# A GNN layer on one core: residuals and biases put into PSUM banks ahead of the products, powers of several blocks joined, edge rows normalised on VectorE

**Profiler page.** One profiled execution on the slowest core, in us unless ns is written; L12 is line 12 of the kernel. 1 busy time (PEld: TensorE's weight loads), 2 busy tenths in 40 slices (PEclk: granted clock), 3 DMA queues, 4 the chain that ended last, 5 costly groups with the idle time before them and its releaser, 6 DMA issues. The chain is left out here.

```text
span 1097.5 us, 22877 instructions
## 1 busy us (share of the span) xinstructions
PE 1016.6 (93%) x6778; PEld 877.5 (80%) x6876; DVE 939.4 (86%) x3077; ACT 958.8 (87%) x2354; POOL 909.4 (83%) x649
## 2 busy tenths in 40 slices
PE   2247999999999999999999999999999999999998
PEld 1135888888888888888888888888888888878887
DVE  6568979999999989989989989989989989988642
ACT  1357989999999999999999999999999999989773
POOL 5679888899999899999899999989999999876720
PEclk9657999999999999999999999999999999999999
DMA  7777789655555555555554554554555554433211
GB/s 232 214 208 209 225 299 321 165 142 133 118 140 131 126 135 131 128 134 131 133 134 120 135 140 114 138 138 111 143 135 112 142 134 120 127 79 90 57 55 39
DMA packets 110163, 156.87 MB, mean 143 GB/s; under 512 B 24531, under 2 KB 50303, under 8 KB 110030
## 3 DMA queue, kind: packets, MB, share of 16 engines
q1 hardware_dynamic: 70054, 128.99, 37.9%
q0 software_dynamic: 37760, 25.66, 16.4%
q10 hardware_dynamic: 2216, 0.66, 0.3%
HBM read 90.61 MB, written 64.61 MB: 141 GB/s over the span
## 5 line engine op out<-in xcount | busy, mean ns | idle before, releaser
L433 POOL DMA_INDIRECT aggr_sums<-e_merged,e_index x196 | 331.3, 1690 | 68.2 <-issue 42.3
L934 PEld LDWEIGHTS p_out<-wf,n_act 128*128 128x128 f32 x3136 | 365.5, 192 | 3.6
L934 PE MATMUL p_out<-wf,n_act 128*128 128x128 f32 x3136 | 365.9, 275 | 0.1
L503 ACT ACTIVATE n_act<-p_f,bf1e_col 128x512 f32<-128x512 f32 x392 | 268.8, 686 | 47.7 <-PE p_f L890 47.5
L422 POOL DMA_INDIRECT e_x<-in_x,e_cols x196 | 231.3, 1180 | 50.1 <-issue 48.3
L890 PE MATMUL p_f<-n_z2T_high,wf_low 128*128 128x512 f32 x392 | 202.1, 515 | 7.8 <-ACT n_act L503 7.0
L494 ACT ACTIVATE n_z<-n_relu,n_shift,n_rstd 128x128 f32<-128x128 f32 x392 | 161.3, 485 | 26.9 <-DVE n_shift L682 26.9
L461 POOL TENSOR_TENSOR n_rstd<-n_var,minus_half 128x8 f32<-128x8 f32 x98 | 174.5, 1780 | 5.9 <-DVE n_var L703 3.6
L469 POOL TENSOR_TENSOR n_rstd<-n_var,minus_half 128x4 f32<-128x4 f32 x98 | 144.9, 1479 | 35.1 <-DVE n_var L835 35.0
L531 ACT ACTIVATE n_h<-n_relu,n_rstd 128x128 f32<-128x128 f32 x392 | 158.3, 406 | 0.0
L890 PE MATMUL p_f<-n_z2T_low,wf_high 128*128 128x512 f32 x392 | 155.2, 396 | 0.0
(11 more groups left out here) (95 smaller groups left out, 1742.5 us busy)
## 6 DMA issues: line engine op xcount, KB each, us to landing
n_x<-in_x SPq DMA_DIRECT2D x97, 256.0 KB, 2.7
n_aggr<-aggr_sums SPq DMA_DIRECT2D x97, 256.0 KB
out_dram<-n_out SPq DMA_DIRECT2D x97, 256.0 KB, 4.4
aggr_sums<-zeros SPq DMA_DIRECT2D x13, 1024.0 KB, 6.2
e_dst<-in_dst_rows SPq DMA_DIRECT2D x49, 256.0 KB, 4.2
e_attr<-in_attr SPq DMA_DIRECT2D x48, 256.0 KB, 3.2
aggr_sums<-zeros SPq DMA_DIRECT2D x6, 2048.0 KB, 9.0
e_x<-in_x,e_cols POOLq DMA_INDIRECT x196
```

Of the source, the lines that this page charges most:

```text
L433: nc.gpsimd.indirect_dma_start(out=aggr, out_offset=bass.IndirectOffsetOnAxis(ap=e_index[0:r, s, j:j + 1], axis=0), in_=e_merged[0:r, s, j ...
L503: nc.scalar.activation(n_act[:, k, :, 0:b.rows], p_f[k % 2][:, :, 0:b.rows], ACT.Gelu, bias=bf1e_col[:, k:k + 1]).then_inc(s_act, 1)
L934: last = nc.tensor.matmul(p_out[0:b.rows, j, :], n_act[:, k, j, 0:b.rows], wf2[:, k, :], start=False, stop=(k == KF - 1), skip_group_check ...
```

**Timings so far.**

| engine | busy us | share of the span | instructions |
|---|---|---|---|
| TensorE matmul (PE) | 1016.6 | 93% | 6778 |
| TensorE weight load (PEld) | 877.5 | 80% | 6876 |
| VectorE (DVE) | 939.4 | 86% | 3077 |
| ScalarE (ACT) | 958.8 | 87% | 2354 |
| GpSimd (POOL) | 909.4 | 83% | 649 |

**Computes.**

```python
h  = relu((x - mean(x)) / sqrt(var(x) + 1e-5))              # rows of x
xn = layernorm(h, g1, b1)
msg  = relu(xn[src] + edge_attr)
aggr = segment_sum(msg, dst, num_segments=N)
t  = (1 + eps_gin) * xn + aggr
h2 = h + relu(t @ Wg1 + bg1) @ Wg2 + bg2
f  = gelu(layernorm(h2, g2, b2) @ Wf1 + bf1) @ Wf2 + bf2     # exact gelu
out = x + h2 + f
```

**Patch.**

- The seed of the bank `p_gout` is no longer a bias matmul: ScalarE writes the normalised residual `h` into the bank (`seed_gout`), and TensorE's products add to it. VectorE adds the bias when it reads the bank. The buffer `n_h` goes.
- The seed of `p_out` is written by VectorE: `n_x2 + n_x`; the bias is again added at the reading. The buffer `n_x2b` goes, as do the bf16 parts of the biases.
- GpSimd's powers of one step, 8 columns for a new block, 4 for the second norm of a block three steps older, and 4 for an edge chunk in every second step, become one instruction of 12 or 16 columns.
- ScalarE's normalisation of edge rows and VectorE's shift for it go; VectorE subtracts the mean and multiplies by `g1` ahead of the power (four quarter passes), and multiplies by the power and adds the attributes behind it (four more).
- The preparation of parameters stands behind the first half chunk in the program, without the bias parts; two matmuls on finite data open the two seeded banks.
- Each zeroing DMA covers half the rows, and one is issued per step. Rings of 6 and 3 buffers become 8 and 4. TensorE's order of two stages is swapped.

```diff
-NODE_TURN = 6
+NODE_TURN = 8
...
-        e_x, e_attr, e_relu, e_z, e_attrb, e_sum, e_msg, e_merged = (
-            sb(f"e_{n}", [P, 3, J, D]) for n in ("x", "attr", "relu", "z", "attrb", "sum", "msg", "merged"))
+        e_x, e_attr, e_relu, e_zg, e_attrb, e_sum, e_msg, e_merged = (
+            sb(f"e_{n}", [P, 3, J, D]) for n in ("x", "attr", "relu", "zg", "attrb", "sum", "msg", "merged"))
...
-        n_x, n_h, n_x2b = (sb(f"n_{n}", [P, 6, J, D]) for n in ("x", "h", "x2b"))
-        n_aggr, n_relu, n_x2 = (sb(f"n_{n}", [P, 3, J, D]) for n in ("aggr", "relu", "x2"))
+        n_x = sb("n_x", [P, 8, J, D])
+        n_aggr, n_relu, n_x2 = (sb(f"n_{n}", [P, 4, J, D]) for n in ("aggr", "relu", "x2"))
-        n_var = sb("n_var", [P, 6, 2, J])
-        n_rstd = sb("n_rstd", [P, 6, 2, J])
-        n_var2 = sb("n_var2", [P, 6, J])
-        n_shift, n_rstd2 = (sb(f"n_{n}", [P, 6, J]) for n in ("shift", "rstd2"))
+        n_var = sb("n_var", [P, 8, 4, J])
+        n_rstd = sb("n_rstd", [P, 8, 4, J])
...
+        def bias_of(which, rows):
+
+            return bias_row[0:rows, which].unsqueeze(1).to_broadcast([rows, J, D])
+
+        def after_three(b):
+
+            return (b.k + 3) % 8
+
+        FIRST_JOINED = 4
+
+        def joined(c, apart):
+
+            return not apart and c.k >= FIRST_JOINED
+
+        def block_beside(c):
+
+            return 2 * c.k - 2 * LEAD + 1
...
-            def zero_parts_begun(t):
-
-                return 2 if t < 0 else min(len(ZERO_PARTS), 3 + t)
-
-            def set_to_zero(parts):
-
-                for part in parts:
+            def zero_halves_begun(t):
+
+                return 4 if t < 0 else min(2 * len(ZERO_PARTS), 6 + t)
+
+            def set_to_zero(halves):
+
+                for half in halves:
+                    part, second = half // 2, half % 2
                     lo, hi = ZERO_PARTS[part]
+                    lo, hi = (lo, (lo + hi) // 2) if second else ((lo + hi) // 2, hi)
...
+            def power(r, s, lo, hi):
+
+                return nc.gpsimd.tensor_tensor(n_rstd[0:r, s, lo:hi], n_var[0:r, s, lo:hi],
+                                               minus_half[0:r, 0:(hi - lo) * J].rearrange("p (a j) -> p a j", j=J),
+                                               ALU.pow)
...
             def step(node, edge, halves, apart):
-                if (b := node(1)) is not None:
-                    r, s = b.rows, b.slot(6)
+                b, ending = node(1), node(4)
+                together = b is not None and ending is not None and b.rows == ending.rows
+                if b is not None:
                     pool.wait_ge(s_nvar, b.at + 1)
-                    nc.gpsimd.tensor_tensor(n_rstd[0:r, s], n_var[0:r, s],
-                                            minus_half[0:r].rearrange("p (a j) -> p a j", j=J),
-                                            ALU.pow).then_inc(s_nrstd, 1)
+                    if together:
+                        pool.wait_ge(s_var2, ending.at + 1)
+                    c = edge(2) if 0 in halves else None
+                    with_chunk = c is not None and joined(c, apart)
+                    if with_chunk:
+                        assert together and block_beside(c) == b.k
+                        pool.wait_ge(s_evar, c.at + 1)
+                    power(b.rows, b.slot(8), 0, 4 if with_chunk else 3 if together else 2).then_inc(s_nrstd, 1)
+                if ending is not None and not together:
+                    pool.wait_ge(s_var2, ending.at + 1)
+                    power(ending.rows, after_three(ending), 2, 3).then_inc(s_rstd2, 1)
                 if 1 in halves and not 0 in halves:
                     merged_first(edge, apart)
-                if (b := node(4)) is not None:
-                    r, s = b.rows, b.slot(6)
-                    pool.wait_ge(s_var2, b.at + 1)
-                    nc.gpsimd.tensor_tensor(n_rstd2[0:r, s], n_var2[0:r, s], minus_half[0:r, 0:J],
-                                            ALU.pow).then_inc(s_rstd2, 1)
                 if 0 in halves and (c := edge(4)) is not None:
                     pool.wait_ge(q_scatter[c.slot(3)], SCATTERED * c.uses(3) + PAIR_SCATTERED)
                     scatter_pair(c, 1)
-                if 0 in halves and (c := edge(2)) is not None:
+                if 0 in halves and (c := edge(2)) is not None and not joined(c, apart):
                     r, s = c.rows, c.slot(3)
                     pool.wait_ge(s_evar, c.at + 1)
                     nc.gpsimd.tensor_tensor(e_rstd[0:r, s], e_var[0:r, s, 1], minus_half[0:r, 0:J],
...
+            def seed_gout(b, js):
+                r = b.rows
+                for j in js:
+                    last = nc.scalar.activation(p_gout[0:r, j, :], n_relu[0:r, b.slot(4), j, :],
+                                                ACT.Identity, scale=n_rstd[0:r, b.slot(8), 0, j:j + 1])
+                if js[-1] == J - 1:
+                    last.then_inc(s_nh, 1)
...
-                for k in range(max(KF, J)):
-                    if k < KF and (b := node(6)) is not None:
-                        gelu(b, k)
-                    if k < J and (b := node(2)) is not None:
-                        if k == 0:
-                            act.wait_ge(s_nrstd, b.at + 1)
-                            reached(act, s_x2, b.at - 5)
-                        r = b.rows
-                        last = nc.scalar.activation(n_h[0:r, b.slot(6), k, :], n_relu[0:r, b.slot(3), k, :],
-                                                    ACT.Identity, scale=n_rstd[0:r, b.slot(6), 0, k:k + 1])
-                        if k == J - 1:
-                            last.then_inc(s_nh, 1)
-                    if k == 0 and 1 in halves and 0 not in halves:
-                        merged_rows(edge(3))
-                    if k == 1 and (b := node(3)) is not None:
-                        hidden(b)
+                if (b := node(6)) is not None:
+                    gelu(b, 0)
+                if (b := node(3)) is not None:
+                    act.wait_ge(s_nrstd, b.at + 1)
+                    reached(act, s_x2, b.at)
+                    if b.is_number(0):
+                        act.wait_ge(s_seeded, 2)
+                    seed_gout(b, (0, 1))
+                if 1 in halves and 0 not in halves:
+                    merged_rows(edge(3))
+                if (b := node(6)) is not None:
+                    gelu(b, 1)
+                if (b := node(3)) is not None:
+                    hidden(b)
+                    seed_gout(b, (2, 3))
+                if (b := node(6)) is not None:
+                    gelu(b, 2)
+                    gelu(b, 3)
...
-                if 1 in halves and (c := edge(2)) is not None:
-                    act.wait_ge(s_eshift, c.at + 1)
-                    reached(act, s_ezg, c.at - 2)
-                    per_row(e_z[:, c.slot(3)], e_relu[:, c.slot(3)], e_rstd[:, c.slot(3)],
-                            e_shift[:, c.slot(3)], c.rows).then_inc(s_ez, 1)
...
-                    act.wait_ge(s_rstd2, b.at + 1)
+                    if b.fixed and b.k >= NB - 4:
+                        act.wait_ge(s_rstd2, b.k - (NB - 5))
+                    else:
+                        act.wait_ge(s_nrstd, b.at + 4)
...
-                nc.vector.tensor_copy(bias_part[:, 0], bias_row).then_inc(s_part, 1)
...
-                for i in range(3):
-                    for j in range(J):
-                        last = nc.vector.tensor_copy(bias_rows[32 * i:32 * i + 1, :, j, :],
-                                                     bias_part[32 * i:32 * i + 1, i])
-                last.then_inc(s_rows, 1)
...
-            def edge_shift(c):
-                if c is not None:
-                    r, s = c.rows, c.slot(3)
-                    dve.wait_ge(s_erstd, c.at + 1)
-                    reached(dve, s_ez, c.at - 2)
-                    nc.vector.scalar_tensor_tensor(e_shift[0:r, s], e_stat[0:r, s, 1, :, 1], -1.0, e_rstd[0:r, s],
-                                                   ALU.mult, ALU.mult).then_inc(s_eshift, 1)
...
-                    nc.vector.scalar_tensor_tensor(e_var[0:r, s, 1], e_stat[0:r, s, 1, :, 2], 1.0 / D, e_var[0:r, s, 0],
+                    to = n_var[0:r, block_beside(c) % 8, 3] if joined(c, apart) else e_var[0:r, s, 1]
+                    nc.vector.scalar_tensor_tensor(to, e_stat[0:r, s, 1, :, 2], 1.0 / D, e_var[0:r, s, 0],
                                                    ALU.mult, ALU.add).then_inc(s_evar, 1)
...
+                    if c.is_number(0):
+                        dve.wait_ge(s_rows_out, 1)
+                    reached(dve, s_esum, c.at - 2)
+                    for j in range(J):
+                        last = nc.vector.scalar_tensor_tensor(e_zg[0:r, s, j, :], e_relu[0:r, s, j, :], e_stat[0:r, s, 1, j, 1:2],
+                                                              g1_row[0:r], ALU.subtract, ALU.mult)
+                    last.then_inc(s_ezg, 1)
...
                 if ending is not None:
```

(123 more changed lines are left out.)

81 lines of the change are left out of this document (21 added, 60 removed).

**After the run.** Run time went down by 2.4%.

The kernel with the change takes 1074.28 us (median of 4 runs, 1073.51 to 1076.07) against 1100.28 us of the kernel before on the same chip: a ratio of 0.9757, 95% interval 0.9737 to 0.9777. The change makes it 26 us faster. The profiled execution took 1073.51 us, with a span of 1071.8 us.

A forecast was written before the change was run, and what follows sets the result against it. The prediction took TensorE to bound the kernel, ScalarE close behind. Bias matmuls (0.44 us a block) less seed charge (0.1) were put at net 0.35 us times 92, 32 us, plus 3 at the start: 1064 us, range 1045 to 1083.

The forecast's parts named there:

- the matmuls are the source: On TensorE the two bias matmuls go, each holding it 0.22 us: 0.44 us a block.
- TensorE sets the pace: Roughly 92 of 98 blocks run at 10.17 us, set by TensorE, busy 297.9 of 300 us, with ScalarE close behind.
- The size, 35 us forecast: Whole kernel: net 0.35 us a block times 92 is 32 us, plus 3 us at the start.
- VectorE's need of 9.6 us a block: VectorE after the change: some 0.2 us a block added by edge normalisation, a 1.25 us wait gone, about 9.6 us needed.
- The price of a quarter pass: Edge normalisation on VectorE: four quarter passes take 0.87 us together, eight replacing two full passes of 1.33 us.
- The 0.1 us charged for two seed pieces ahead of the second GELU: Two seed pieces of 0.41 us stand between the first two GELUs instead of one, costing 0.1 us a block.
- ScalarE and GpSimd do not bound: ScalarE loses four edge passes a chunk, GpSimd two powers of about 1.5 us for a wider one; neither bounds.
- The start: 3 us forecast for preparation and zeroing together: At the start of the kernel, shorter preparation and gentler zeroing gain 3 us.
- The rival: a stretch by the seed order and by the late power, to 1112 us: Seeds before the second GELU and the power awaiting second statistics stretch a block 0.6 us together: about 1112 us; slower 0.10.

**Why the prediction was right in direction and range and missed steps.**

- **What made the kernel faster.** Two bias matmuls of 0.22 us each leave TensorE in every block, and finer zeroing speeds up the start. With two matmuls of zeros put back in their places and all else of the change kept, a block (the mean distance of outputs between blocks 8 and 80) took 10.30 us instead of 10.01, and the kernel 1101.55 us against 1100.77 before, ratio 1.0007. That the loss comes to the whole gain of 26 us is a sum of two: up to block 8 that kernel was still 7.1 us ahead of the kernel before, and then it fell back, at 10.30 us a block against 10.18. So the forecast that the matmuls are the source was right. That TensorE sets the pace was right only by a little: taken out of the kernel before alone, the matmuls gave 14 us and 0.11 us a block, with ScalarE busy 291 of 300 us. ScalarE must be relieved too; with the edge rows left on ScalarE the change took 1090.05 us instead of 1074.28. The gains of the parts do not add up.
- **The size, 35 us forecast, 26 measured.** The forecast had a block fall by 0.35 us in 92 blocks, 32 us, and the start by 3. Between blocks 8 and 80 a block fell from 10.18 to 10.01 us, 0.17; all blocks behind block 8 gave 18 us. VectorE makes 0.10 of the missing 0.18 us: the change left it with no wait for another engine to speak of (0.6 us in 600) and 295 of 300 us busy, and with two full passes in place of the eight quarter passes a block took 9.91 us. The other 0.08 us lie between TensorE and ScalarE, which in that lighter kernel wait for each other (31.9 and 39.9 us in 600); which of their holds it is, stays open.
- **The step that failed: VectorE's need of 9.6 us a block.** The forecast added 0.2 us to VectorE's busy time of 9.4 and so left it below the 9.83 us that it expected of TensorE. VectorE needs 10.0. Before, it needed 9.45 us, the block of 10.18 us less its waits of 42.6 us in 59 blocks. Two terms came on top, and one of them was sized at half, the other put at nothing.
  - *The price of a quarter pass* was taken from `tensor_scalar`, which reads one tensor: 0.87 us for four. The new passes are `scalar_tensor_tensor`, which reads two, and four of them take 1.13 to 1.16 us. From start to start that is 0.27 us each, against 0.20. The edge rows cost VectorE 2.13 us a chunk after the change and 1.33 before, so 0.40 us a block were added and not 0.2. The Trainium skill, page "VectorE: DVE Perf Modes", section "The perf-mode tier table (the rule you actually need)", has `tensor_scalar` on float32 in SBUF at its 2x mode and `tensor_tensor` at 1x, because a second tensor takes the second read port. By that table, as an estimate that takes the new pass for a `tensor_tensor`, 128 columns at 1x take 0.07 us more than at 2x; the trace agrees with 0.07 us between the two instructions.
  - *The write of the seed into `p_out`* stands right behind VectorE's own reading of that bank and waits for its end: it starts 0.79 us after that reading, where the next instruction started 0.60 us after it before. That is 0.19 us a block. Less the 0.04 us of the shift that went, the two add up to the 0.55 us measured. Whether the write is cheaper elsewhere in the order was not tried.
- **The 0.1 us charged for two seed pieces ahead of the second GELU.** With all TensorE matmuls back, a block took 10.30 us where the kernel before took 10.18, so the rest of the change costs TensorE 0.12 us, close to the charge. That the seeds are the cause is likely, not shown: they stand on the chain of work that sets that kernel's pace, but the order of two of TensorE's stages changed with them.
- **"ScalarE and GpSimd do not bound" held, by a small margin.** GpSimd's 272 of 300 us fell to 247, ScalarE's 287 to 270, and VectorE waits for neither. But ScalarE is free only because the edge rows left it: with them kept there, a block took 10.14 us and TensorE's waits for the GELU rose to 56.3 us from 40.5.
- **The start: 3 us forecast for preparation and zeroing together, about 8 measured.** The eight blocks behind block 0 gained 8.2 us, and with the zeroing put back to whole parts the kernel took 1082.42 us, 8.1 us more. Block 8 then ended at 202.28 us, against 192.75 with the change and 200.89 before: up to there the finer zeroing makes the whole gain, and the other parts cost 1.4 us. The DMA traffic from 112 to 205 us was 280 GB/s before, 281 with whole parts and 186 after; VectorE's wait for gathered edge rows there was 6.4, 4.9 and 0 us. The later preparation of parameters shows no gain: block 0 ends at 112.78 us after the change and at 112.76 before. But that end lies between 111.5 and 116.1 us in the kernels with the finer zeroing, one trace of each, so this half of the term is not resolved.
- **Luck in the total.** The blocks behind block 8 gave 18 us of 32 forecast, the start 8 of 3. The two errors point in opposite directions, so the total came out closer than its steps.
- **The end.** From block 84 to 96, beyond the last edges, a block fell from 9.18 to 8.84 us, by 0.34 us: there VectorE has room, and 0.44 less 0.1 is 0.34 (the forecast had it as 0.35). With the matmuls of zeros back it took 9.30 us.
- **The rival: a stretch by the seed order and by the late power, to 1112 us.** It did not come. The seeds do hold TensorE: moving all of them behind the first two GELUs cut TensorE's waits for the GELU from 40.5 to 14.2 us but made the kernel 10 us slower, as TensorE then waited 25.3 us in front of the product that needs the seed. Of the late power, VectorE shows no wait; ScalarE waits 31.4 us in 600 for the shift that hangs on it, and whether that stretches the block was not tried by itself.

**What to carry to other kernels.**

When an instruction is taken from the engine that sets the pace, ask in the same sum where the next engine stands: here 0.17 of 0.44 us a block came off, as VectorE, loaded in the same change, was full at 10.01 us, and even a lighter VectorE brought only 0.27. Count an engine's own short holds with its passes, as that in front of a write into a bank which it has just read. Price a new pass by an instruction with the same number of tensors, and prefer one full pass to four quarter passes: 0.60 us against 1.05 to 1.08 here. Test a part both ways, alone in the kernel before and taken out of the kernel after: alone the matmuls gave 14 us, taken back they cost 27.

**What the runs showed of the hardware.**

- ScalarE writes a 128x128 float32 piece with a per-row scale in 365 ns into PSUM and took 406 ns into SBUF. The Trainium skill, page "ScalarE: Activation LUTs", section "Step-by-step: what each stage is for", calls PSUM the lower-latency port of the two; the trace agrees, with 41 ns a piece.
- GpSimd's power over 128 partitions took 1479, 1780, 2355 and 2954 ns for 4, 8, 12 and 16 columns: one of 12 takes less than one of 4 and one of 8, but from 8 columns on each further column costs about 150 ns.
- A 128x512 bf16 matmul that the profile shows as 0.38 us holds TensorE for 0.22 us when a product follows: read the distance of starts. Beyond the last edges two of them cost 0.45 us a block, 9.30 against 8.84.
- On VectorE an instruction behind a 128x512 float32 pass starts 0.60 us after it when it does not wait for it. When it waits for the end of that pass by a semaphore, it started 0.79 us after it (the write into `p_out`), or 0.73 us (the second pass over `e_sum` in the kernel before).
